# Reordering the set-up of a two-block transformer kernel: first loads, modulation, gate chain, table spreading and dummy products

**Profile.** How to read it: one execution, slowest core, us unless ns; L and a number is a source line. 1 busy time by engine, 2 the same in 40 slices (tenths; PEclk the granted TensorE clock), 3 DMA queues, 4 the chain that set the end, 5 groups by cost and what they waited for, 6 DMA issues and landing times.

```text
span 759.7 us, 15838 instructions
## 1 busy us (share of the span) xinstructions
PE 652.3 (86%) x5340; PEld 430.5 (57%) x5340; DVE 523.2 (69%) x1259; ACT 477.0 (63%) x1055; POOL 312.8 (41%) x484
## 2 busy tenths in 40 slices
PE   5786988888898889786598999899899799999995
PEld 3333444444444435375465555565565588989985
DVE  3466799999999715756578888889888334444445
ACT  1015888888888865301287898898899663444331
POOL 2214255355354331037575777777778300000000
PEclk9857999999999996989688999999999889999999
DMA  7306132123223000000210210220120000000000
GB/s 310 86 3 234 28 88 70 47 69 80 58 49 91 4 2 0 1 0 1 56 46 12 56 42 20 53 54 21 41 56 2 1 1 1 15 8 8 7 8 14
DMA packets 17852, 33.07 MB, mean 44 GB/s; under 512 B 4506, under 2 KB 10819, under 8 KB 17268
## 3 DMA queue, kind: packets, MB, share of 16 engines
q1 hardware_dynamic: 17604, 28.97, 14.1%
q0 software_dynamic: 176, 3.17, 1.2%
HBM read 8.95 MB, written 1.07 MB: 13 GB/s over the span
## 4 chain that ended last, share of the span: by engine, by line
PE 50%; DVE 21%; ACT 13%; issue 10%; POOL 4%; DMA 1%; SPq 0%; ACTq 0%; DVEq 0%; POOLq 0%
PE bank L1637 9%; DVE negmax L952 8%; PE bank L1584 6%; PE bank L1320 5%; PE bank L1341 4%; PE bank L1512 4%; ACT prob L789 4%; PE bank L1367 3%; PE bank L1523 3%; PE bank L1423 2%; PE bank L1502 2%; ACT hid L846 2%; DVE negmax L1138 2%; DVE clip L1131 2%; PE bank L1291 2%
## 5 line engine op out<-in xcount | busy, mean ns | idle before, releaser
L952 DVE TENSOR_REDUCE negmax<-bank 128x2 f32<-128x512 f32 x256 | 164.0, 684 | 38.8 <-PE bank L1320 37.9
L671 ACT ACTIVATE probs<-bank 128x512 f32<-128x512 f32 x256 | 139.1, 596 | 41.6 <-PE bank L1327 39.2
L616 POOL TENSOR_TENSOR dec<-clip,w_late 128x512 f32<-128x512 f32 x128 | 139.2, 1093 | 49.0 <-DVE clip L1131 40.4
L789 ACT ACTIVATE prob<-dec,negmax 128x256 f32<-128x256 f32 x256 | 116.6, 510 | 16.4 <-DVE negmax L1138 15.4
L1131 DVE TENSOR_SCALAR clip<-bank 128x512 f32<-128x512 f32 x128 | 87.0, 680 | 30.9 <-PE bank L1502 29.0
L846 ACT ACTIVATE hid<-bank,w_late 128x256 f32<-128x256 f32 x144 | 57.9, 472 | 72.2 <-PE bank L1584 72.0
L1512 PE MATMUL bank<-w_early,prob 128*128 128x128 f32 x512 | 86.9, 294 | 14.7 <-ACT prob L789 14.2
L1320 PEld LDWEIGHTS bank<-stack 32*128 32x128 f32 x512 | 41.3, 192 | 82.2 <-DVE negmax L952 53.4
L1320 PE MATMUL bank<-stack 32*128 32x256 f32 x512 | 67.3, 338 | 22.7 <-DVE negmax L952 16.3
L1138 DVE TENSOR_REDUCE negmax<-dec 128x2 f32<-128x512 f32 x128 | 86.2, 674 | 0.0
L1341 PE MATMUL bank<-probs,v 128*32 128x256 f32 x1024 | 82.8, 396 | 3.3 <-ACT ot L677 3.2
(11 more groups left out here) (229 smaller groups left out, 964.9 us busy)
## 6 DMA issues: line engine op xcount, KB each, us to landing
stack<-hl SPq DMA_DIRECT2D x96, 128.0 KB
stack<-hl SPq DMA_DIRECT2D x128, 64.0 KB, 2.1
w_late<-in_late SPq DMA_DIRECT2D x1, 3379.0 KB, 14.6
tabs<-table_rows POOLq DMA_DIRECT2D x1, 3072.0 KB, 12.2
w_early<-in_early SPq DMA_DIRECT2D x1, 1160.0 KB, 5.2
x_all<-in_x SPq DMA_DIRECT2D x1, 1024.0 KB, 7.3
out<-x_all SPq DMA_DIRECT2D x8, 128.0 KB, 1.9
stack<-zeros SPq DMA_DIRECT2D x32, 16.0 KB
```

Of the source, the lines that this page charges most:

```text
L616: gp.tensor_tensor(dec[:, u % 4, :], clip[:, u % 2, :], wl("decay"), ALU.mult).then_inc(c_mul, 1)
L671: nc.scalar.activation(probs[:, r % 2, j, :], ps_t[n % 3][:, :], ACT.Exp, scale=SCALE0).then_inc(s_exp, 1)
L789: ins = nc.scalar.activation(prob1[:, h % 2, t * T:(t + 1) * T], dec[:, h % 4, t * T:(t + 1) * T], ACT.Exp, bias=negmax1[:, h % 4, t:t + 1])
L952: nc.vector.tensor_reduce(negmax[:, g, w, :, j], ps_s[n % 3][:, :].rearrange("p (t k) -> p t k", t=NT), AX.X, ALU.max, negate=True).then_i ...
```

**Starting point.**

| | before |
|---|---|
| median of 3 runs | 759.98 us (759.32 to 761.77) |
| profiled execution | 761.29 us, its span 759.7 us |
| PE, DVE, ACT, POOL busy | 652.3, 523.2, 477.0, 312.8 us |
| first maximum (L952) starts | 29.09 us |

**Reference program.**

```python
mod = (_silu(L0_c) @ L0_wmod).reshape(8, 6, 1, -1)              # the same for block 1
sa, ca, ga, sb, cb, gb = (mod[:, 0], mod[:, 1], mod[:, 2], mod[:, 3], mod[:, 4], mod[:, 5])
ga = (2 * (ga >= 0) - 1) * jnp.maximum(jnp.abs(ga), 0.25)       # gb likewise
h = _layernorm(x) * (1 + ca) + sa
x = x + ga * attention0(h)      # 16 heads of 8, softmax(q1 k1) - lamb * softmax(q2 k2), layernorm, gamma, beta, (1 - lamb)
h = _layernorm(x) * (1 + cb) + sb
x = x + gb * experts0(h)        # top 2 of 16 experts, gelu, layernorm, gamma, beta
# block 1: the same with a latent attention and 8 + 1 experts
```

**Patch.**

- Loads: x of batch 0 first, then the first 400 columns of the early weights (conditions, identity, two chunks of `wmod0`), then their rest, the rows, and the rest of x.
- The set-up computes two modulation columns of eight; the other six, the gate rows and the gammas come on TensorE after the projections of batch 0 (`before_first`), with two warm-up products instead of five.
- The gate chain on VectorE takes 8 operations in place of 12, after two for the remaining modulation columns, and runs in one piece before the steps of batch 0, behind the zeroing of half of the stack.
- `tabs` is spread by eight transfers of 384 KB, one for each batch at the end of its body on the sync queue, in place of one of 3 MB.
- The three dummy products in each of the steps p = 0 to 8 of batch 0 are gone.

```diff
...
 W9_STEPS = 19
-SET_STEPS = 17
+SET_STEPS = 15
 EARLY_HIDDEN = 6
...
 TOPK_WARM = 56
-EARLY = [("ct", 2 * B), ("wmod0", 6 * C), ("wmod1", 6 * C), ("wqk0", 4 * C), ("wv0", C), ("ident", 128)]
+EARLY = [("ct", 2 * B), ("ident", 128), ("wmod0", 6 * C), ("wqk0", 4 * C), ("wv0", C), ("wmod1", 6 * C)]
 LATE = [("wg", E0), ("w1", E0 * F0), ("b1", NF0), ("w2", NF0 * C), ("iota", E0), ("blocks", B),
...
 EARLY_AT, N_EARLY = spans(EARLY)
+FIRST = EARLY_AT["wmod0"][0] + 2 * C
 LATE_AT, N_LATE = spans(LATE)
...
         def _(sp):
-            sp.dma_start(w_early[:, :], early).then_inc(s_in, 16)
-            sp.dma_start(x_all[:, :, :], x).then_inc(s_xin, 16)
+            sp.dma_start(x_all[:, 0:NT, :], x[:, 0:NT, :]).then_inc(s_x0, 16)
+            sp.dma_start(w_early[:, 0:FIRST], early[:, 0:FIRST]).then_inc(s_in, 16)
+            sp.dma_start(w_early[:, FIRST:], early[:, FIRST:]).then_inc(s_in2, 16)
             sp.dma_start(w_rows[:, :], rows).then_inc(s_rows, 16)
+            sp.dma_start(x_all[:, NT:, :], x[:, NT:, :]).then_inc(s_xin, 16)
             sp.dma_start(w_late[:, :], late).then_inc(s_late, 16)
...
                     load_stack(b + 1, 1)
+                if has(b, 0):
+                    if b == 0:
+                        sp.wait_ge(s_rows_d, 16)
+                    ge(sp, s_tabs[b % 2], 16 * (b // 2))
+                    sp.dma_start(tabs[:, b, :, :].rearrange("p a c -> p (a c)"),
+                                 rows_d[b:b + 1, :].broadcast_to([128, 6 * C])).then_inc(s_tabs[b % 2], 16)
             run_loop(sp, body, past=2)
...
                     gp.wait_ge(s_ln[1][4], c + 1)
-                    if isinstance(c, int) and c == 0:
-                        gp.wait_ge(s_tabs, 16)
+                    gp.wait_ge(s_tabs[c % 2], 16 * (c // 2 + 1))
                     gp.tensor_tensor(og[:, :, :], on[:, :, :], tabs[:, ds(c), 0, :].broadcast_to([128, NT, C]),
...
                 gp.dma_start(rows_d[:, :], tab8[:, :, :].rearrange("b a c -> b (a c)")).then_inc(s_rows_d, 16)
-            def rows_in():
-
-                rows_out()
-                gp.wait_ge(s_rows_d, 16)
-                gp.dma_start(tabs[:, :, :, :].rearrange("p b a c -> p (b a c)"),
-                             rows_d.rearrange("b x -> (b x)").unsqueeze(0).broadcast_to([128, B * 6 * C])
-                             ).then_inc(s_tabs, 16)
+            def blocks_in():
+
                 gp.wait_ge(s_late, 16)
...
                 ins.then_inc(s_gs, 1)
-            gp.wait_ge(s_xin, 16)
-            run_loop(gp, body, rows_in, past=2)
+            gp.wait_ge(s_x0, 16)
+            run_loop(gp, body, blocks_in, past=2, first=rows_out)
             def experts0(b, i, last=False):
...
             nc.scalar.activation(silu_t[:, :], we("ct"), ACT.Exp, scale=-1.0).then_inc(s_seta, 1)
-            act.wait_ge(s_setp, 2)
-            nc.scalar.activation(gate8[:, :, :].rearrange("p a c -> p (a c)"), ps_a[0][0:8, :],
-                                 ACT.Copy).then_inc(s_rowc, 1)
             def exp_fill(b, m):
...
             def rows_copied():
+                act.wait_ge(s_setp, 2)
+                nc.scalar.activation(gate8[:, :, :].rearrange("p a c -> p (a c)"), ps_a[0][0:8, :],
+                                     ACT.Copy).then_inc(s_rowc, 1)
+                nc.scalar.activation(gpos[:, :, :].rearrange("p a c -> p (a c)"), ps_a[0][0:8, :],
+                                     ACT.Abs).then_inc(s_rowc, 1)
                 act.wait_ge(s_setp, 4)
...
             nc.vector.memset(stack[:, 0:2, :, :, :].bitcast(F32), 0.0).then_inc(s_const, 1)
-            nc.vector.memset(stack[:, 2:4, :, :, :].bitcast(F32), 0.0).then_inc(s_const, 1)
             dve.wait_ge(s_seta, 1)
...
             mods = ps_m[0][:, 0:8 * B].rearrange("p (k b) -> p k b", b=B)
-            link(nc.vector.tensor_copy(mod_c[:, 0::2, :], mods[:, 0::2, :]))
-            link(nc.vector.tensor_scalar(mod_c[:, 1::2, :], mods[:, 1::2, :], 1.0, None, ALU.add))
+            link(nc.vector.tensor_copy(mod_c[:, 0, :], mods[:, 0, :]))
+            link(nc.vector.tensor_scalar(mod_c[:, 1, :], mods[:, 1, :], 1.0, None, ALU.add))
             flat = lambda t: t[:, :, :].rearrange("p a c -> p (a c)")
-            def gates(part):
-
-                if part == 0:
-                    dve.wait_ge(s_rowc, 3)
-                    link(nc.vector.tensor_scalar(flat(gpos), flat(gate8), 0.0, None, ALU.is_ge))
-                    link(nc.vector.tensor_scalar(flat(gmax), flat(gate8), 0.25, None, ALU.max))
-                    link(nc.vector.tensor_tensor(flat(gmax), flat(gmax), flat(gpos), ALU.mult))
-                if part == 1:
-                    link(nc.vector.tensor_scalar(flat(gate8), flat(gate8), -0.25, None, ALU.min))
-                    link(nc.vector.tensor_scalar(flat(gpos), flat(gpos), -1.0, 1.0, ALU.mult, ALU.add))
-                    link(nc.vector.tensor_tensor(flat(gate8), flat(gate8), flat(gpos), ALU.mult))
-                if part == 2:
-                    link(nc.vector.tensor_tensor(flat(gate8), flat(gate8), flat(gmax), ALU.add))
-                    link(nc.vector.tensor_scalar(lam_c[:, 1:2], lam_c[:, 0:1], -1.0, 1.0, ALU.mult, ALU.add))
-                    link(nc.vector.tensor_tensor(tab8[:, 0:2, :], gam8[:, 0:2, :],
-                                                 gate8[:, 0:1, :].broadcast_to([8, 2, C]), ALU.mult))
-                if part == 3:
-                    link(nc.vector.tensor_scalar(tab8[:, 0:2, :], tab8[:, 0:2, :], lam_c[0:8, 1:2], None, ALU.mult))
-                    link(nc.vector.tensor_tensor(tab8[:, 2:4, :], gam8[:, 2:4, :],
-                                                 gate8[:, 1:2, :].broadcast_to([8, 2, C]), ALU.mult))
-                    link(nc.vector.tensor_copy(tab8[:, 4:6, :], gate8[:, 2:4, :]))
-                    assert steps[0] == SET_STEPS
+            def gates():
+
+                dve.wait_ge(s_setp, 4)
+                link(nc.vector.tensor_copy(mod_c[:, 2::2, :], mods[:, 2::2, :]))
+                link(nc.vector.tensor_scalar(mod_c[:, 3::2, :], mods[:, 3::2, :], 1.0, None, ALU.add))
+                dve.wait_ge(s_rowc, 4)
+                link(nc.vector.tensor_scalar(flat(gmax), flat(gate8), 0.0, 2.0, ALU.is_ge, ALU.mult))
+                link(nc.vector.tensor_scalar(flat(gpos), flat(gpos), 0.25, None, ALU.max))
+                link(nc.vector.scalar_tensor_tensor(flat(gate8), flat(gmax), 1.0, flat(gpos), ALU.subtract, ALU.mult))
+                link(nc.vector.tensor_scalar(lam_c[:, 1:2], lam_c[:, 0:1], -1.0, 1.0, ALU.mult, ALU.add))
+                link(nc.vector.tensor_scalar(gam8[:, 0:2, :], gam8[:, 0:2, :], lam_c[0:8, 1:2], None, ALU.mult))
+                for layer in range(2):
+                    rows_l = slice(2 * layer, 2 * layer + 2)
+                    link(nc.vector.tensor_tensor(tab8[:, rows_l, :], gam8[:, rows_l, :],
+                                                 gate8[:, layer:layer + 1, :].broadcast_to([8, 2, C]), ALU.mult))
+                link(nc.vector.tensor_copy(tab8[:, 4:6, :], gate8[:, 2:4, :]))
+                assert steps[0] == SET_STEPS
             def ln_stats(i, b, src):
...
                         split_max(b, p // 4)
-                    if b == 0 and p in (0, 2, 4, 6):
-                        gates(p // 2)
                     if p == 1 and has(b, 1):
+                        if b == 0:
+                            dve.wait_ge(s_xin, 16)
                         ge(dve, s_ln[0][4], b + 1)
...
                 nc.vector.tensor_tensor(wkv[:, :], wl("wkt"), wl("wvt"), ALU.add).then_inc(c_w, 1)
-            dve.wait_ge(s_xin, 16)
-            run_loop(dve, body, past=2, aside=fold)
+            def more_zeros():
+
+                nc.vector.memset(stack[:, 2:4, :, :, :].bitcast(F32), 0.0).then_inc(s_const, 1)
+                gates()
+
+            dve.wait_ge(s_x0, 16)
+            run_loop(dve, body, past=2, first=more_zeros, aside=fold)
             steps[0] = 0
...
             pe.wait_ge(s_set, 3)
-            for l in range(2):
-                for i, chunk in enumerate((0, 1, 3, 4)):
-                    k = 4 * l + i
-                    ins = mm(ps_m[0][:, k * B:(k + 1) * B], we(f"wmod{l}", chunk * C, C), silu[:, l * B:(l + 1) * B],
-                             start=True, stop=True)
-            ins.then_inc(s_setp, 1)
-            for l in range(2):
-                for i, chunk in enumerate((2, 5)):
-                    k = 2 * l + i
-                    ins = mm(ps_a[0][0:8, k * C:(k + 1) * C], silu[:, l * B:(l + 1) * B], we(f"wmod{l}", chunk * C, C),
-                             start=True, stop=True)
-            ins.then_inc(s_setp, 1)
-            pe.wait_ge(s_rows, 16)
-            pe.wait_ge(s_const, 4)
-            mm(ps_a[1][0:8, :], ones[0:1, 0:8], wr("gammas"), start=True, stop=True).then_inc(s_setp, 1)
-            mm(ps_b[0][:, 0:1], ones[0:1, 0:128], wr("lamb"), start=True, stop=True).then_inc(s_setp, 1)
-            pe.wait_ge(s_set, 5)
```

(35 more changed lines are left out.)

**After the run.** Change in run time: -2.7%.

The changed kernel took 738.67 us (median of 4 runs, 738.45 to 743.19) against 759.73 us for the kernel before (median of 4 runs, 759.32 to 761.77): 21.1 us less, ratio 0.9726 with the 95% interval 0.9696 to 0.9755.

What follows compares the result with a forecast made beforehand. The prediction took TensorE's instruction stream to set the pace in the set-up and first batch of the first attention layer. Its terms, -2.2 - 7.5 - 6.5 + 1.5 = -14.7 us, gave 745.3 us, range 740.5 to 750.5.

Steps and rivals of the forecast that it cites:

- all three sources: Set-up and first batch of the first attention layer: set-up 2.2 us, first nine steps 7.5 us, table spreading 6.5 us gained.
- the term for the set-up: Set-up before the first attention batch: VectorE's first maximum starts at 26.9 instead of 29.1 us, 2.2 us gained.
- The table: Between the K projections at 54.96 and 89.08: splitting the 3 MB transfer removes stall and half clock after it, 6.5 us gained.
- The dummies: First nine steps of batch 0: some 11 us of dummy products between maxima and next scores go, 7.5 us kept as gain.
- the lost clock: First batch: without dummies TensorE's clock probably stays at half until the second scores join in, 1.5 us lost.
- The strongest way to slower: Batch 1: TensorE stays at half clock throughout, up to 20 us more, about 765 us; chance of slower 0.02.

**Why the prediction was right in kind and wrong in size.**

Forecast were 745.3 us in a range of 740.5 to 750.5, with 0.95 for faster; measured 738.67, below the range. The direction and all three sources were right. The sum was 14.7 us against 20.65 us by the positions in the trace.

**Main cause.** The time came from three places of like size, all in the first 70 us. Done one after the other and read at the K projection of batch 2: spreading the table per batch in the kernel before, 8.0 us (89.08 to 81.04); taking the dummies out besides, 5.2 us (to 75.85); the reordered set-up with its shorter gate chain besides, 7.4 us (to 68.43). In another order the shares shift by about 1 us: the dummies alone gave 4.0 us, the table after them 9.3.

**Where the sum failed.** The step that failed is the term for the set-up: it was put at 2.2 us and was worth 7.4, which is 5.2 of the missing 5.9 us. The table, put at 6.5, gave 8.0: 1.5 us more. The dummies less the lost clock were put at 7.5 - 1.5 = 6.0 and gave 5.2, 0.8 us less.

**Set-up, forecast 2.2 us: the term that failed most.** The set-up is worth 7.4 us. Two parts were missing.
- I put the first maximum at 26.9 us; it came at 24.43. I had priced the six moved modulation columns by the eight of the set-up before (3.56 us for eight, so 2.7 for six). They took 1.50 us, because behind the projections TensorE had come to its full rate: 0.125 us for each of 12 passes against 0.22 us for each of 16. Two executions of the same set-up in which the full rate came later show what this is worth: with the columns at 2.73 us, and the gamma products ahead of them slower too (1.87 us instead of 1.22), the first maximum came at 26.44 in the changed kernel with one table transfer. In the changed kernel with the dummies back it came at 26.95, of which 0.4 us are the dummies of step p = 0. For that slower case the forecast of 26.9 was about right; that TensorE could be at its full rate there was left out.
- I charged the gate chain ahead of the first maximum but did not credit that it leaves the steps. With the dummies and the tables as changed and the old set-up, the first steps took 21.08 us; in the changed kernel 17.55. Putting the new, shorter chain back between the maxima cost 1.5 of these 3.5 us. The other 2.0 us equal the work by which the chain is shorter (5.4 to 3.4 us of VectorE); that they come from it is argued, no run had the old chain in the new set-up.

**First steps, forecast 7.5 us for the dummies.** The distance from the first maximum to the K projection of batch 1 fell by 8.3 us, close to the forecast, and that is luck: the dummies are the smaller figure. With these alone taken out of the kernel before it went from 25.87 to 21.07 us, 4.8 us, and the first maximum came 0.7 us earlier, together 5.5. The other 3.5 us are those of the set-up above. The forecast's argument that a step can't fall under its two maxima left out that the old gate chain stood between them: with dummies and transfer as changed but the old set-up, VectorE was busy 5.4 to 5.8 of each 6 us of these steps.

**Clock, forecast 1.5 us lost.** TensorE did stay at half clock without the dummies. Stretches of the changed kernel (columns: us, busy time and count of PE, PEld, DVE, ACT, POOL, granted clock, DMA share, GB/s):

```profile
20.00:25.00 5.00, 3.60 (x11) 1.32 (x10) 4.05 (x11) 0.64 (x2) 0.30 (x1) 0.62 0.64 159
25.00:30.00 5.00, 3.46 (x16) 2.42 (x16) 4.36 (x12) 0.38 (x1) 1.81 (x5) 0.50 0.66 165
30.00:35.00 5.00, 3.09 (x15) 1.92 (x15) 4.65 (x12) 0.27 (x1) 0.00 (x0) 0.50 0.02 5
35.00:40.00 5.00, 4.19 (x22) 2.59 (x20) 3.48 (x8) 1.16 (x2) 1.15 (x2) 0.50 0.00 0
40.00:45.00 5.00, 4.53 (x33) 2.60 (x33) 2.96 (x6) 3.12 (x7) 1.43 (x4) 0.50 0.02 7
45.00:50.00 5.00, 3.83 (x57) 1.53 (x49) 4.93 (x9) 3.64 (x8) 4.92 (x8) 0.99 0.31 74
```

It is at 0.50 from before 25 to 45 us and full from 45 on, when the second scores have joined in. From 25 to 35 us PE is busy 3.1 to 3.5 of 5 us and VectorE 4.4 to 4.7: VectorE sets the pace there, and not TensorE's stream, as the forecast had it. From 35 to 45 us TensorE is the busier (4.19 and 4.53 of 5), but there the kernel before was at half clock too, dummies and all (0.50 from 34 to 46 us, 0.58 to 52). What the clock is worth in the early steps shows in the changed kernel with one table transfer, where it was granted in full to 28 us and the first scores took 0.59 us instead of 0.79:

```profile
28.00:30.00 2.00, 1.25 (x8) 0.82 (x8) 1.96 (x8) 0.24 (x1) 0.18 (x1) 0.84 0.59 165
```

Its first steps took 17.24 us, those of the changed kernel 17.55: 0.3 us by one trace of each, and not 1.5. Besides, I had counted the cost twice: the 7.5 us were already taken for scores at half clock.

**Table, forecast 6.5 us.** It was 8.0 us with nothing else changed and 9.3 once the dummies are out (85.12 to 75.85). The mechanism, loads for the next scores held up by the 3 MB transfer, was right: in the changed kernel with one 3 MB transfer again, a 16 KB load landed 9.9 us after its issue and the K projection of batch 2 came 9.45 us later behind that of batch 1. The size was off because I measured the excess against the steady 27.15 us of a batch. Without the transfer that stretch took 26.3 us, perhaps because the first batch has no older one to finish (no run tests that); and the split cost nothing there, where I had kept 0.5 us. In the kernel before, the landing of the held loads is not in the trace, so which of them TensorE waited for is inferred; that the stall goes with the transfer is measured. The Trainium skill, in "DMA: Bandwidth & Descriptors", section "Issuing engines are not separate DMA queues", says that transfers of the sync, scalar and GpSimd engines run on the same 16 DMA engines and interleave. The runs agree: the 3 MB went out on the GpSimd queue and a 16 KB load of the sync queue landed only with it, 9.9 us after its issue. Whether pieces or one transfer on the sync queue would have done the same is not tested.

**The strongest way to slower,** TensorE at half clock through batch 1 at a cost of up to 20 us, did not come: the clock was full from 45 us on, only 3 us behind the K projection of batch 1 at 41.98.

**What to carry to other kernels.**

When work is moved, price it twice: what it costs where it arrives, and what it frees where it leaves. Here the first steps became 3.5 us shorter when the gate chain left them, beside what taking out the dummies gave, and the forecast had nothing for it. A large transfer that nobody waits for soon is still expensive if small loads on the path are in flight with it: here one of 3 MB cost 8 to 9.5 us and eight of 384 KB, each issued when its batch was done, cost nothing that the traces show. Look at what is issued in the microseconds around a large transfer. A dummy product that keeps the clock up is worth only what the clock gives on the path: here the full clock in the early steps was worth some 0.3 us, and the dummies, which stood between a maximum and the next scores, cost 4.8 to 5.4 us.

**What the runs showed of the hardware that was not expected.**

In the first 17 us the page and the stretches give a granted clock of 1.00, and yet TensorE ran at half its later rate: a K projection took 2.07 us at 13.5 us and 1.13 us at 68.4 and 95.6; it took 2.00 us at 42 us, where the granted clock is 0.50. So until its first change the record does not show the rate here; the products do. The Trainium skill, "TensorE: Matmul & The Clock Gate", section "Seeing it yourself", warns that the clock's trace events have been seen to be unreliable and asks for a cross-check; the trace agrees, with 1.00 recorded beside the 2.07 us.

When the full rate comes varies between executions of the same instructions. In the changed kernel and in that with the gate chain between the maxima the gamma products at 17.3 us already took 1.2 us, and the six columns 1.50 us. In the changed kernel with one table transfer and in that with the dummies back the gamma products took 1.87 us, the six columns 2.73 us and the four warm-up passes 3.5 to 3.8 us instead of 2.8, though nothing before them was edited. This moved the first maximum by some 2 us. The rate that came early also went early: in the changed kernel the granted clock fell to 0.50 within the warm-up passes, by 22 us, and the first scores took 0.79 us; in the changed kernel with one table transfer it held 1.00 to 28 us and they took 0.59. Why it came at one time or the other stays open.
